# All batches of x on chip, stages of neighbouring batches interleaved, z in a reflected basis with a constant last channel

### Which function is being tuned?

```python
xn = layernorm(x)                       # x: 4 batches of 2048 tokens x 256 channels, f32
# linear attention without a softmax, on layernorm(xn) * norm_w + norm_b
q, k, v = split(h @ qkv_w.T + qkv_b)
o = ((q @ k.T) / sqrt(256)) @ v
attn = xn + (o @ proj_w.T + proj_b)
# router: 16 experts, top 1, 512 places for each expert, first come first served
score = softmax(xn @ Wg + bg); gate = max(score); idx = argmax(score)
pos = place of the token among those of its expert
y = relu(xn @ W1[idx] + b1[idx]) @ W2[idx] + b2[idx]
ffn = where(pos < 512, y * gate, 0)
out = x + attn + ffn
```

### What was edited?

The loop over two turns becomes straight code, in which stages of three batches lie side by side. Four batches of x have a buffer each, and the sum is made and stored in place. ScalarE makes most of z, and the pair's remainder is computed from PSUM, so the float32 copy of the transposed z is gone; the logits are computed from the rounded and the remainder part, with router weights in two parts side by side. Rows and weights are reflected so that a normalised row has a zero last channel; that channel is set to the constant 1, so the Gram matrix has 256 columns in place of 257, and the constant row of the output comes from the last row of M. The code of an expert is as before.

```diff
-UNITS = ((0, slice(0, J)), (1, HALVES[0]), (1, HALVES[1]))
+UNITS = ((0, 0, J), (1, 0, J), (2, 0, J), (3, 0, JH), (3, JH, J))
...
-        xs = two("xs", [P, J, C], stack=early)
-        z = two("z", [P, J, ZW], stack=early)
+        z = two("z", [P, J, C], stack=early)
+        xs = two("xs", [P, J, C], stack=early)
...
+        xs.append(sb("xs2", [P, J, C], stack=early))
...
+        xs.append(sb("xs3", [P, J, C], stack=early))
...
-                    for c in range(KC):
-                        last = mm(g_ps[c][:, c * P:C + 1], z[q][:, j, c * P:(c + 1) * P], z[q][:, j, c * P:C + 1],
-                                  start=(j == 0), stop=(j == J - 1))
+                    mm(g_ps[:, 0:C], z[b % 2][:, j, 0:P], z[b % 2][:, j, :], start=(j == 0), stop=False)
+                    last = mm(g_ps[:, C:C + P], z[b % 2][:, j, P:C], z[b % 2][:, j, P:C], start=False, stop=(j == J - 1))
...
-                        last = mm(unit_bank[:, (j - j0) * E:(j - j0 + 1) * E], zT[:, c, j * P:(j + 1) * P], wg[:, c, :],
-                                  start=(c == 0), stop=(c == KC - 1))
+                        mm(to, zT_hi[b % 2][:, c, rows], wg2[:, c, :], start=(c == 0), stop=False)
+                        last = mm(to, zT_lo[b % 2][:, c, rows], wg2[:, c, :], start=False, stop=(c == KC - 1))
...
-                    last = mm(y, ones_r[:], c_parts[q][:], start=False, stop=True)
...
+            for k in range(PAIRS):
+                out_pair(0, k)
+                transposes(2, k)
+                if k == 0:
+                    logits(1, PAIRS - 1)
+                gram(2, k)
+                if k > 0:
+                    logits(2, k - 1)
+                if k == 1:
+                    chain_mirror(1)
+                if k == 2:
+                    prefix(1)
+                if k == 3:
+                    chain_t(1)
+                if k == 5:
+                    chain_m(1)
+
+            for k in range(PAIRS):
+                out_pair(1, k)
+                transposes(3, k)
...
+            for k in range(PAIRS):
+                gram(3, k)
...
+            for k in range(PAIRS):
+                out_pair(2, k)
...
+            for k in range(PAIRS):
+                out_pair(3, k)
+                if k == PAIRS - 3:
+                    xn_transposes(0, 0)
...
+            def normalise(b, k):
+                act.wait_ge(scales_ready, group_of(b, k) + 1)
+                if b >= 2 and k == 0:
+                    act.wait_ge(g_done, b - 1)
+                for j in (2 * k, 2 * k + 1):
+                    last = nc.scalar.activation(z[b % 2][:, j, 0:CZ], xs[b][:, j, 0:CZ], ACT.Identity,
+                                                bias=zbias[b][:, j:j + 1], scale=rstd[b][:, 1, j:j + 1])
+                last.then_inc(z_on_act, 1)
...
+            def low_zT(b, k):
+                dve.wait_ge(zT_hi_ready, pairs_before(b, k) + 1)
+                pair = tr_ps[k % 2][:].rearrange("p (c t) -> p c t", c=KC)
+                v.tensor_tensor(zT_lo[b % 2][:, :, pair_columns(k)], pair,
+                                zT_hi[b % 2][:, :, pair_columns(k)].bitcast(F32), ALU.subtract).then_inc(zT_lo_ready, 1)
```

More of the change, by code:

```diff
@@ L57, in program, with tiles_of, pairs_before @@
     orows = out.rearrange("b t c -> (b t) c")
[L59 to L65, removed]
+    def tiles_of(a, b, js):
+        if b < NB - 1:
+            return a.rearrange("b (p j) c -> b p j c", j=J)[b, :, js, :]
+        h = js.start // JH
+        return a.rearrange("b (h p j) c -> b h p j c", h=2, j=JH)[b, h, :, js.start - h * JH:js.stop - h * JH, :]
+    LOADS = [[slice(0, 4), slice(4, 8), slice(8, 12), slice(12, 16)]] + [[slice(0, JH), slice(JH, J)]] * (NB - 1)
+    def pairs_before(b, k):
+        return PAIRS * b + k
     with ExitStack() as ctx:
@@ L151, in program @@
         r1 = sb("r1", [P, 8, J])
[L152 to L161, removed]
+        total = [sb(f"total{u}", [P, E]) for u in range(len(UNITS) + 1)]
+        dst = each("dst", [P, J], U32)
+        meta = each("meta", [P, J, META])
         b2b = two("b2b", [P, C])
@@ L215, in program @@
+        xr_on_act = sem("xr_on_act")
+        xr_on_pool = sem("xr_on_pool")
+        o_done = sem("o_done")
+        o_summed = sem("o_summed")
+        o_stored = [sem(f"o_stored{b}") for b in range(NB)]
         w1_loaded = sem("w1_loaded")
@@ L266, in program, with z_wait, xr_wait, group_of @@
         res_stored = [sem(f"res_stored{q}") for q in range(2)]
+        def z_wait(engine, b, k):
+            if (b, k) in Z_ON_DVE:
+                engine.wait_ge(z_on_dve, Z_ON_DVE.index((b, k)) + 1)
+            else:
+                engine.wait_ge(z_on_act, Z_ON_ACT.index((b, k)) + 1)
+        def xr_wait(engine, b, k):
+            if (b, k) in XN_ON_POOL:
+                engine.wait_ge(xr_on_pool, XN_ON_POOL.index((b, k)) + 1)
+            else:
+                engine.wait_ge(xr_on_act, XN_ON_ACT.index((b, k)) + 1)
+        def group_of(b, k):
+            return next(n for n, (gb, lo, hi) in enumerate(GROUPS) if gb == b and lo <= 2 * k < hi)
+        def pair_columns(k):
+            return slice(2 * k * P, (2 * k + 2) * P)
+        def logit_bank(u):
+            return lg_ps[u % 2]
+        def unit_of(b, k):
+            return b if b < NB - 1 else b + k // (PAIRS // 2)
         def weight_piece(q, n):
@@ new lines, in _ @@
+            sp.wait_ge(table_cleared, 16)
+            for n in range(2):
+                load_x(3, n)
+            halves = (slice(0, PAIRS // 2), slice(PAIRS // 2, PAIRS))
+            store(0, halves[0])
+            store(0, halves[1])
+            sp.wait_ge(g_done, NB - 1)
+            load_weights(0)
+            store(1, halves[0])
+            store(1, halves[1])
+            store(2, halves[0])
+            sp.wait_ge(meta_scattered, NB * J * 16)
+            sp.dma_start(rec[:].rearrange("p (e m) -> p e m", e=E),
+                         table.rearrange("(e p s) m -> p e (s m)", e=E, s=S)).then_inc(rec_loaded, 16)
@@ L365, in _ @@
[L365 to L384 removed]
+            pool.wait_ge(consts_made, 16)
@@ new lines, in _, with add_xn @@
+            nc.gpsimd.memset(scan_mask[J][:].rearrange("p (e j) -> p e j", j=J)[:, :, 0:1], 0.0)
+            nc.gpsimd.memset(scan_mask[JH][:].rearrange("p (e j) -> p e j", j=JH)[:, :, 0:1], 0.0).then_inc(consts_made, 1)
+            def add_xn(b, k):
+                n = group_of(b, k)
+                pool.wait_ge(factors_ready, n + 1)
+                z_wait(pool, b, k)
+                for u in range(2):
+                    j = 2 * k + u
+                    last = nc.gpsimd.tensor_scalar(xs[b][:, j, :], xs[b][:, j, :], rp1[b][:, j:j + 1], nmr[b][:, j:j + 1],
+                                                   ALU.mult, ALU.add)
+                last.then_inc(xr_on_pool, 1)
@@ new lines, in _ @@
+            add_xn(0, 0)
+            add_xn(0, 1)
+            pool.wait_ge(shift_ready, 1)
+            for o in range(6):
+                last = nc.gpsimd.tensor_scalar(wqkv[:, o, 0:CZ], wqkv[:, o, 0:CZ], shift[:, o:o + 1], None, ALU.subtract)
+            last.then_inc(w_shifted, 1)
+            add_xn(0, 2)
+            add_xn(0, 3)
+            pool.wait_ge(table_cleared, 16)
+            for u, (b, j0, j1) in enumerate(UNITS):
+                if u == len(UNITS) - 1:
+                    pool.wait_ge(g_done, NB)
+                    for q in range(2):
+                        nc.gpsimd.memset(xg[q][:], 0.0).then_inc(idx_copied, 1)
+                pool.wait_ge(meta_ready, u + 1)
+                for j in range(j0, j1):
@@ L439, in _ @@
             gather_x(1, 1)
-            pool.wait_ge(o_summed, NB * PAIRS + 1)
-            for q in range(2):
-                pool.wait_ge(o_stored[q], NB // 2 * 32 + 1)
+            pool.wait_ge(o_done, NB * PAIRS)
             for q in range(2):
@@ L446, in _ @@
             copied[0] += 2
+            for b in range(NB):
+                pool.wait_ge(o_stored[b], 32)
             for q in range(2):
@@ L508, in _, with transposes @@
-            last.then_inc(setup_pe, 1)
-            pe.wait_ge(router_w_loaded, 48)
-            def transposes(q, k):
+            pe.wait_ge(router_w_loaded, 32)
+            mm(ch_ps[:, 0:E], share0[:], wg[:, 0, :], start=True, stop=False)
+            mm(ch_ps[:, 0:E], share1[:], wg[:, 1, :], start=False, stop=True).then_inc(wg_shift_done, 1)
+            pe.wait_ge(consts_made, CONSTS)
+            def transposes(b, k):
+                n = pairs_before(b, k)
+                z_wait(pe, b, k)
+                if n >= 2:
+                    pe.wait_ge(zT_lo_ready, n - 1)
@@ L527, in gram, with logits @@
                     last.then_inc(g_done, 1)
-            def logits(q, k):
-                unit_bank, j0 = logit_bank(q + k // (PAIRS // 2) if q else 0), JH if q and k >= PAIRS // 2 else 0
+            def logits(b, k):
+                u = unit_of(b, k)
+                j0 = UNITS[u][1]
+                if (b, k) == (0, 0):
+                    pe.wait_ge(wg_ready, 1)
```

(415 more changed lines are left out.)

780 lines of the change are left out of this document (290 added, 490 removed).

### Where does the old version spend its time?

How to read it: one execution, slowest core, us unless ns; L and a number is a source line. 1 busy time by engine, 2 the same in 40 slices (tenths; PEclk the granted TensorE clock), 3 DMA queues, 4 the chain that set the end, 5 groups by cost and what they waited for, 6 DMA issues and landing times.

```text
span 653.5 us, 11441 instructions
## 1 busy us (share of the span) xinstructions
PE 601.0 (92%) x3721; PEld 537.8 (82%) x3721; DVE 411.0 (63%) x885; ACT 318.8 (49%) x512; POOL 372.0 (57%) x409
## 2 busy tenths in 40 slices
PE   6989729999696999999999999999999999999993
PEld 5888628879695787798999899899899989989983
DVE  2997414567962655676677568567666756856741
ACT  1526126013441432368558557756845855775560
POOL 1261750403517565287777777677777777767322
PEclk9988855999978799899999999999999999999997
DMA  7200000456000065536634553562553355266100
GB/s 267 109 1 2 2 1 1 130 182 204 0 0 2 3 199 166 194 103 212 209 112 153 200 163 106 192 199 72 170 200 111 125 196 171 94 201 206 42 27 33
DMA packets 49092, 77.82 MB, mean 119 GB/s; under 512 B 9964, under 2 KB 38267, under 8 KB 48048
## 3 DMA queue, kind: packets, MB, share of 16 engines
q1 hardware_dynamic: 35744, 54.10, 24.8%
q0 software_dynamic: 11264, 23.34, 11.4%
q10 hardware_dynamic: 2064, 0.13, 0.2%
HBM read 62.48 MB, written 17.04 MB: 122 GB/s over the span
## 4 chain that ended last, share of the span: by engine, by line
PE 82%; DVE 9%; issue 6%; DMA 1%; SPq 1%; ACT 0%; POOLq 0%; DVEq 0%
PE bank L702 9%; PE bank L703 9%; PE bank L701 9%; PE bank L683 9%; PE bank L684 9%; PE bank L685 9%; PE bank L524 5%; PE bank L584 4%; PE bank L589 3%; DVE z L900 3%; DVE st L875 3%; PE bank L535 3%; PE bank L585 2%; PE bank L586 2%; PE bank L668 2%
## 5 line engine op out<-in xcount | busy, mean ns | idle before, releaser
L819 ACT ACTIVATE relu<-bank,b1T 128x512 f32<-128x512 f32 x128 | 88.4, 691 | 131.1 <-PE bank L685 116.3
L701 PE MATMUL bank<-w_hi,hT_hi 128*128 128x256 f32 x512 | 146.1, 285 | 0.0
L703 PE MATMUL bank<-w_hi,hT_lo 128*128 128x256 f32 x512 | 144.8, 283 | 0.0
L702 PE MATMUL bank<-w_lo,hT_hi 128*128 128x256 f32 x512 | 144.8, 283 | 0.0
L1039 DVE TENSOR_TENSOR hT_lo<-relu,hT_hi 128x512 fp32r<-128x512 f32 x128 | 88.7, 693 | 85.3 <-ACT hT_hi L820 52.1
L385 POOL DMA_INDIRECT slot_records<-meta,dst x64 | 64.5, 1008 | 79.4 <-DVE meta L977 61.4
L683 PE MATMUL bank<-xnT_hi,w_hi 128*128 128x512 f32 x256 | 100.5, 393 | 1.6 <-DVE xnT_lo L1039 1.6
L684 PE MATMUL bank<-xnT_lo,w_hi 128*128 128x512 f32 x256 | 100.5, 393 | 0.0
L685 PE MATMUL bank<-xnT_hi,w_lo 128*128 128x512 f32 x256 | 100.3, 392 | 0.0
L702 PEld LDWEIGHTS bank<-w_lo,hT_hi 128*128 128x128 f32 x512 | 98.2, 192 | 0.0
L701 PEld LDWEIGHTS bank<-w_hi,hT_hi 128*128 128x128 f32 x512 | 98.2, 192 | 0.0
(11 more groups left out here) (157 smaller groups left out, 1004.5 us busy)
## 6 DMA issues: line engine op xcount, KB each, us to landing
w<-in_L_ffn_W SPq DMA_DIRECT2D x32, 1024.0 KB
xs<-in_L_attn_x SPq DMA_DIRECT2D x8, 1024.0 KB, 8.1
out<-z SPq DMA_DIRECT2D x8, 1024.0 KB, 5.4
b2b<-in_L_ffn_b SPq DMA_DIRECT2D x16, 128.0 KB
slot_records<-meta,dst POOLq DMA_INDIRECT x64
xg<-in_L_attn_x,idx_x POOLq DMA_INDIRECT x64
res<-out,idx_o POOLq DMA_INDIRECT x64
out<-res,idx_o POOLq DMA_INDIRECT x64
```

The lines of the kernel that those rows point to most:

```text
L701: mm(y, hT_hi[:, n, rows], w2_hi[q][:, n, :], start=(n == 0), stop=False)
L702: mm(y, hT_hi[:, n, rows], w2_lo[q][:, n, :], start=False, stop=False)
L703: last = mm(y, hT_lo[:, n, rows], w2_hi[q][:, n, :], start=False, stop=(n == HC - 1))
L819: nc.scalar.activation(relu[n % 2][:], h_ps[n % 4][:], ACT.Relu, bias=bias)
```

### What were the times without the change?

| | us |
|---|---|
| median of 3 timed executions | 616.88 (616.82 to 617.49) |
| span of the profiled execution | 653.5 |
| TensorE busy | 601.0 (92%) |
| VectorE busy | 411.0 (63%) |
| ScalarE busy | 318.8 (49%) |
| GpSimd busy | 372.0 (57%) |

### Did it help?

Change in run time: -5.3%.

| | before | after |
|---|---|---|
| median of 4 timed executions, us | 617.18 (616.82 to 622.71) | 586.33 (580.4 to 587.75) |
| span of the profiled execution, us | 653.5 | 586.0 |
| first matmul of the first expert, us of that trace | 269.31 | 202.68 |
| from there to the end, us | 384.2 | 383.3 |

The ratio after to before is 0.9473, with a 95% interval of 0.941 to 0.9537: faster by 5.3%. The experts take the same time in both kernels, so the whole difference lies ahead of the first expert.

The account below looks back on a forecast made before the run. TensorE bounds the experts (368 us, unchanged); the first part falls from 285 to 200 us: 146 work, 14 start, 20 waits, 20 end. Of 85 us off the profiled span, 51 count as gain: 566 us, range 541 to 592.

Parts of the forecast that it names:

- The first part takes 285 of the 653.5 us: Ahead of the experts: about 285 us of the profiled span, left after sixteen experts of some 368 us that don't change.
- 34 us allowed for the halts: Step from 85 us off the profiled span to 51 us of gain, taking TensorE's halts as shorter in timed executions.
- 85, 51 and 566: Microseconds off the profiled span, microseconds of gain counted after allowing for shorter halts, and the forecast time.
- The first part will take 200 us: After the change, ahead of the experts: 146 us of TensorE work, 14 at the start, 20 of waits, 20 at the end.
- 2.60 us for a pair's front work: Transposes, Gram and logits of a pair stay on TensorE: 2.60 us from Gram to Gram, 83 us for 32 pairs.
- 0.75 us for an output tile without the seventh matmul: Output tiles on TensorE fall from 1.21 to 0.75 us each; 64 take 48 us in place of 77.
- 20 us of waits in the interleaved stages: Stages of output and front side by side: TensorE waits 20 us, as VectorE has about as much to do.
- 146 us of TensorE's work: TensorE's need in the first part, including front work, output tiles and some 15 us for chains and fold.
- 20 us at the end for the last records: Before the first expert, the last records must be scattered, read back and gathered: 20 us.
- The halt of 17 us is shorter in the timed executions: TensorE's halt at 79 us and its like taken as shorter there; profiled span 36.6 us over the timed median.
- Halts in straight code could eat the gain: Rival: a 17 us halt with each of five units of records, 85 us, ending near 630; slower given 0.04.

### Why was the prediction right in direction and too large in size?

The main cause of the measured gain is that the seventh matmul of the output tiles, the one of two rows that added the constant row, is gone. Put back alone into the new kernel, on a row of zeros, it raised the time from 584.08 to 602.7 us: 18.6 of the gain of 32.0 us on that chip (some 3 us of it in a stretch where the granted clock was 0.51 in place of 0.82, for which the matmul's part is not shown). The rest of the change, with that matmul in, gains 616.06 - 602.7 = 13.4 us. The second cause is the interleaving: undone alone, it cost 12.4 us (596.46 us), most of it as a lower granted clock and gaps of TensorE in the front (transposes, Gram, logits) of the last batch. The shares hang on the order in which the parts are taken: left out of the old kernel alone, the same matmul brought 10.7 us by the median of five executions and 18.6 us in the one that has a trace, where TensorE then waits 12.0 us for the first expert's rows. Both undone in one kernel was not run, nor was any other part of the change (buffers for all of x, z from ScalarE, the logits from two parts) undone by itself.

- **The first part takes 285 of the 653.5 us: wrong, and this is the step that failed.** It was what 16 experts at 23.0 us leave. An expert in the middle does take 23 us, but from the first expert's first matmul to the end of the program it is 384.2 us before and 383.3 after: beyond 16 times 23.0 us it holds another 15 to 16 us, the same in both kernels and most of it at the end (before, TensorE is busy for 7.1 of the last 17 us). The first part of that trace was 269.3 us. The row that says it, in the timeline of the kernel before:

```profile
269.31 0.64 PE L683 MATMUL bank<-xnT_hi,w_hi 128*128 128x512 f32 x1 [1.57 <-DVE xnT_lo L1039]
```

  With 269.3 in place of 285 the prediction's own sum takes 69 us off the span, and with the same 34 us allowed for the halts it leaves 35 us of gain, 582 us, against 586.33 measured; instead it said 85, 51 and 566.
- **The first part will take 200 us: right in size, in part by luck.** It was 202.7 us in the first trace of the new kernel and 199.35 in the second, but two of its terms, the waits and TensorE's work, missed and offset each other, as told below.
- **2.60 us for a pair's front work, 0.75 us for an output tile without the seventh matmul: right.** They measured 2.55 and 0.72.
- **20 us of waits in the interleaved stages: wrong.** From 79 us, where they begin, until its work ahead of the records is done at 182 us, TensorE waits 0.4 us in the first trace. VectorE, expected to have about as much to do as TensorE, is busy for 71.4 us of these 103. Another 9.5 us of waits lie between 14 and 79 us, where the fronts of the first two batches stand by themselves.
- **146 us of TensorE's work: too little.** From 14 to 182 us it was busy for 158.1 us, 55.6 of them from 14 to 79 us at a granted clock of 0.84; the 16 pairs of that stretch would take 16 x 2.60 = 42 us, beside fold and chain. Work and waits make 168 us there, against the 146 + 20 = 166 of the sum.
- **20 us at the end for the last records: right.** TensorE waits 13.4 us for the first expert's rows, and the transposes of these rows and the two output pairs queued behind them move the first expert to 202.7, 20.7 us after TensorE ran dry at 182.0. Of the 31.4 us of TensorE's work that left with the seventh matmul, 13.2 turned into this wait, which the sum had counted. That GpSimd's queue of the last 32 scatters alone sets it is refuted: without the first 16 of them the time fell by only 2.4 us, since the next one then went out only 1.84 us sooner, when VectorE had completed its records.
- **The halt of 17 us is shorter in the timed executions: right.** Profiled once more, the old kernel had no halt there and a span of 615.6 us, and its first expert started 36 us sooner, against the 34 allowed.
- **Halts in straight code could eat the gain: did not come.** In the new kernel TensorE is busy for 76.6 of the 77 us from 104 to 181, while GpSimd, mostly scattering records, is busy for 46.9 of them.

On the price of the seventh matmul: in the trace of the new kernel with this matmul put back, the weight load of 2 x 128 takes 0.18 us and one of 128 x 128 takes 0.19. The Trainium skill, "TensorE: Matmul & The Clock Gate", section "LDWEIGHTS (loading the stationary operand)", states that a weight load's time goes by its columns and not by the contraction: a load of 32 x 128 takes as long as one of 128 x 128. The trace agrees. In the same trace loads start 0.11 to 0.12 us ahead of their matmuls among 128-row matmuls, and none starts ahead at the two-row one and the one behind it. The Trainium skill, the same page, section "Step-by-step: what each phase is for", says that TensorE pulls a weight load ahead of matmuls in flight where row groups don't conflict or it goes to the background buffer. The trace agrees among the 128-row matmuls; why it stops at the two-row one, no run here shows.

### What carries over to other kernels?

Price a small matmul by the distance of the starts on both sides of it, not by its size: here one of two rows took four times the slot of a full one, and it went away because its row could be folded into an operand that streams anyway. Anchor the part that a change can't touch on the row where that part starts, not on a multiple of its steady period, and hold a profiled span that differs from the timed median by some per cent against a second profile. When the engine that bounds a stage is relieved, look for what runs beside it to the same meeting point: here the wait for the router's records took back 13 us of 31.

### What did the runs show of the hardware that was not expected?

- A matmul of two rows between matmuls of 128 rows cost 0.49 us a tile at the full clock, in a stream that otherwise started a 256-column matmul each 0.12 us.
- The front of the last batch by itself, with gaps of 2.1 us in 20, was run by TensorE at 0.66 and 0.67 of the full clock for 20 us; the front of the third batch by itself, with gaps of 0.4 us in 25, kept 1.00, and interleaved with output pairs the last one kept 1.00, too.
- One execution of the kernel before had TensorE busy for only 2 of 17 us without a releaser in the profile, while GpSimd scattered records; a second profile of the same kernel, with the same scatters, had none.
